# Two stacked graph attention layers: one F32 product a head for layer 0's scores, and two steps of value products in one bank

## The chip, the cores and the metric

The kernel runs on one core of a Trainium2 chip. The metric is the device time of the whole program in microseconds (us). Before the change it is 1596.66 us, the median of three runs (1596.43 to 1599.52).

A core has a matrix engine (PE in the profile's rows, with PEld for its weight loads), VectorE (DVE), ScalarE (ACT), GpSimd (POOL) and SyncE (SP), which issues the DMAs. The engines run side by side, each takes its instructions in the order in which the kernel issued them, and they wait for one another by semaphores. PE writes into PSUM, which has eight banks of 128 partitions by 512 F32 values.

## The reference

The input is 16 graphs of 512 tokens with 256 features, and a boolean adjacency of 512 by 512 for each. There are two layers, each added to its input:

```
h = max(layernorm(x), 0);  x = x + layer0(h, adj)
h = max(layernorm(x), 0);  x = x + layer1(h, adj)

layer 0 (4 heads of 64 features):
  q, k, v = h @ Wq, h @ Wk, h @ Wv
  attn = softmax(where(adj, q k^T / 8, -max))
  out  = (attn v) @ Wo + bo

layer 1 (8 heads of 32 features), m = h @ map_w^T + map_b:
  cos  = normalised m against itself, set to 0 where adj is true
  p    = softmax(where(adj, -1e10, (q k^T) / sqrt(32))), q and k from m
  a    = (cos > 0.1) * p
  out  = relu((a @ values) @ gcn_W^T / (rowsum(a) + 1))
```

Everything is F32. The softmax has 512 columns, so one score tile of 128 queries by 512 keys fills one PSUM bank.

## The kernel before, in words

**Units.** A unit is one tile of 128 query rows of one head: kind X for layer 0 (2 heads in each half of the features, "chunk"), kind Y for layer 1 (4 heads in each half). A step is one query tile of one chunk; it has 2 X units and 4 Y units, and there are 8 steps a graph. Body k of the program handles the X units of graph k+1 and the Y units of graph k-1 side by side. A full body has 48 slots, 6 a step in the order Y0 Y1 X0 X1 Y2 Y3. The bodies at the head of the program hold X units alone, those at its end Y units alone.

**The order of each engine** is written out by hand in a plan. In slot a, PE makes the scores of the slot's unit (for X the two heads together, at X0), then the cosines of the Y unit of slot a-2, then the transposes of the weights of the unit of slot a-5 (`LAG_TURN`, line 35), then the slot's "fills". A fill is a product into one of two work banks (`WORK_BANKS`, line 32): projections, transposes, or the products with values. Of each fill, the bank comes free when ACT or DVE has copied it out, and the fill after next waits for that (`take_work`, line 456). The lists `FILLS` and `HEAD_FILLS` say in which slot each stands.

**The path of a unit.** PE writes scores to one of four score banks. DVE adds the mask and takes the row minimum (line 645). ACT takes the exponential and the row sum (line 777). For Y, DVE selects by the cosine (line 657). For X, DVE inverts the sum (line 653) and POOL multiplies (line 954). PE transposes the 128x512 weights in four pieces (line 444). ACT copies them from a turn bank to the ring `prob_t` of 9 places (`TURN_RING`, line 31; line 786). PE multiplies with the values (`times_values`, lines 505 to 528), 7 slots behind the last unit of the step (`LAG_PV`).

**Layer 0's scores.** The projections q0 and k0 are kept as two F32R parts each, a rounded high part and a remainder (`q0_parts`, `k0_parts`). After the fill, ACT copies the bank to a staging buffer (line 823) and POOL makes the high part (line 901) and the low part (line 903). Of the 64 fills of q0 and k0, 11 at the head of the program are split by DVE straight from the bank (lines 706 and 712). The score of one head is then the sum of four F32R products of 64 rows (lines 475 to 481), issued in turns for head 0 and head 1, whose rows are the lower and upper half of the array.

**The products with values.** One fill "pv" a step. It uses 256 of the bank's 512 columns: 128 for X, 128 for Y. Its matmuls have 32 weight columns (a quarter of the array's width, written "128*32" in the rows), four of them side by side. ACT copies the result to `o_t` (line 799), as one copy of 128x256.

Of the kernel before, what the change touches and what calls it, by code (L numbers as in the profile page):

```python
# [13 lines left out]
P = 128  # L14
# [10 lines left out]
STEPS = 8  # L25
# [5 lines left out]
TURN_RING = 9  # L31
# [3 lines left out]
LAG_COS, LAG_SELECT, LAG_TURN, LAG_PV = 2, 2, 5, 7  # L35
# [60 lines left out]
SPLIT_BY_DVE = ("h0_turn", "q0", "k0", "fold")  # L96
SPLIT_TASKS = ("h0_turn", "q0", "k0", "h1_turn", "q1", "k1", "n_turn")
# [17 lines left out]
class Plan:  # L115


    def __init__(self, graphs):
# [27 lines left out]
        for k in self.bodies:  # L146
            for task, g, part, s in HEAD_FILLS.get(k, ()):
                self.fills[self.slot(k, s)].append((task, g, part))
            for task, g, part, s in HEAD_STEPS.get(k, ()):
                self.steps[self.slot(k, s)].append((task, g, part))  # L150
            if k not in HEAD_SLOTS:
                for task, ahead, part, s in FILLS:
                    if 0 <= k + ahead < graphs:
                        self.fills[self.slot(k, s)].append((task, k + ahead, part))
                for task, ahead, part, s in STEPS_AT:
                    if 0 <= k + ahead < graphs:
                        self.steps[self.slot(k, s)].append((task, k + ahead, part))
            for step in range(STEPS):
                if (k, step) in ended:
                    self.fills[ended[k, step] + LAG_PV].append(("pv", k, step))  # L160
# [3 lines left out]
        self.split_by_dve = {t: n for n, t in enumerate(t for t in self.by_bank if t in early)}  # L164
        self.bank_no = {t: n for n, t in enumerate(self.by_bank)}
# [12 lines left out]
        for t in self.by_bank:  # L178
            engine = "dve" if t in self.split_by_dve else EMPTIES.get(t[0], "act")
            emptied[engine] += 1  # L180
            self.out[t] = engine, emptied[engine]
# [15 lines left out]
    def slot(self, k, s):  # L197
        return self.first[k] + s

# [13 lines left out]
def attention_layers(nc, x, adj, wq, wk, wv, wo, bo, map_w, map_rows, map_b, map_b_cols,  # L213
# [17 lines left out]
    with ctx:  # L231
# [23 lines left out]
        q0_parts, k0_parts = sb("q0_parts", [P, DC, 2, tokens], F32R), sb("k0_parts", [P, DC, 2, tokens], F32R)  # L255
# [80 lines left out]
        def parts_of(task, part):  # L336
# [6 lines left out]
            if task in ("q0", "k0"):  # L343
                dst = q0_parts if task == "q0" else k0_parts
                return dst[:, part, 0, :], dst[:, part, 1, :]
# [96 lines left out]
        def _(pe):  # L442
# [24 lines left out]
            def scores(u):  # L467
# [3 lines left out]
                if u.kind == "X":  # L471
                    if u.tile == 0:
                        wait_parted(pe, "q0", u.graph, u.chunk)
                        wait_parted(pe, "k0", u.graph, u.chunk)
                    for n, (a, b) in enumerate(((0, 0), (0, 1), (1, 0), (1, 1))):
                        for v, dst in zip(pair, banks):
                            rows = slice(D0 * v.j, D0 * v.j + D0)
                            made = nc.tensor.matmul(dst[:, :], q0_parts[rows, u.chunk, a, q], k0_parts[rows, u.chunk, b, :],  # L478
                                                    start=n == 0, stop=n == 3)
                            if n == 3:  # L480
                                made.then_inc(scores_ready, 1)
# [23 lines left out]
            def times_values(dst, k, step):  # L505
# [6 lines left out]
                if step == 0 and ys:  # L512
                    wait_out(pe, "mv", k - 1, QT - 1)
                for c in range(QT):
                    for u in xs:

                        for i in range(0, D0, D1):
                            last = nc.tensor.matmul(dst[D0 * u.j + i:D0 * u.j + i + D1, 0:P],  # L518
# [3 lines left out]
                for c in range(QT):  # L522
                    for u in ys:
                        last = nc.tensor.matmul(dst[D1 * u.j:D1 * u.j + D1, P:2 * P],  # L524
# [56 lines left out]
            def fill(key):  # L581
                task, g, part = key
                dst = take_work(key)
                if task == "pv":
                    last = times_values(dst, g, part)
                elif task in ("fold", "fold_bias"):
                    last = fold(dst, part)
                else:
                    await_operands(task, g, part)
# [44 lines left out]
        def _(dve):  # L634
# [56 lines left out]
            def empty(key):  # L691
# [6 lines left out]
                elif task == "fold_bias":  # L698
                    nc.vector.tensor_tensor(qk_b_cols[:, :], src[:, 0:2 * DC], qk_b_cols[:, :], ALU.add).then_inc(emptied, 1)
                elif key in plan.split_by_dve:  # L700
# [65 lines left out]
        def _(act):  # L766
# [13 lines left out]
            def copy_turned(u):  # L780
                act.wait_ge(turned, u.n + 1)
                if u.n >= TURN_RING:
                    old = plan.units[u.n - TURN_RING]
                    body = old.graph - 1 if old.kind == "X" else old.graph + 1
                    act.wait_ge(bank_filled, plan.bank_no["pv", body, old.step] + 1)
# [3 lines left out]
            def empty(key):  # L789
# [3 lines left out]
                if task == "pv":  # L793
# [3 lines left out]
                               t * P:(t + 1) * P]  # L797
                    cols = src[:, 0 if has_x else P:2 * P if has_y else P]
                    nc.scalar.copy(rows, cols.rearrange("p (w q) -> p w q", q=P)).then_inc(emptied, 1)
                elif task == "v0":  # L800
                    nc.scalar.copy(v0[:, 2 * part:2 * part + 2, :],
                                   src[:, :].rearrange("p (t d) -> p t d", t=2)).then_inc(emptied, 1)
                else:
# [201 lines left out]
```

## Time and profile before

| | us |
|---|---|
| median of three runs | 1596.66 |
| the profiled execution | 1601.45 |
| its span, first to last instruction | 1599.7 |
| PE busy | 1495.7 (94%) |
| ACT busy | 1135.4 (71%) |
| DVE busy | 1094.4 (68%) |
| POOL busy | 991.6 (62%) |
| chain that ended last: PE, POOL, ACT | 57%, 22%, 10% |

The mean granted clock of PE is 0.993 of full speed. A body in the middle takes about 96 us; the stretch of full bodies runs from about 142 to 1440 us. In the rows, the shape behind a matmul such as 64*128 is rows by columns of the weights, and "64x512" is what streams through them. A matmul's duration holds its way through the array as well as its streaming, so consecutive ones overlap; the distance between two starts is what one costs. Where a timeline row holds several instructions ("x8"), its first number is the start of the first, its second the time until the end of the last.

### The profile page before, as it was taken

What the parts mean: (1) busy time and instruction counts of PE and PEld (TensorE: products, weight loads), DVE (VectorE), ACT (ScalarE), POOL (GpSimd) and SP (SyncE); (2) the same over time, 40 slices, a digit from 0 to 9 for tenths busy, and PEclk for the clock granted to TensorE, in tenths of its full rate; (3) what the DMA queues carried; (4) which work ended last, traced back from release to release, by engine and by line L of the source; (5) the groups of instructions that cost most, each with busy time, mean ns of one, the idle gap of its engine ahead of it and who ended that gap; (6) DMA issues with size and microseconds to landing.
All of it is one profiled execution on the core that took longest, in us unless ns stands there. A gap on an engine that the chain in (4) does not pass through costs nothing.

```text
span 1599.7 us, 43839 instructions
## 1 busy us (share of the span) xinstructions
PE 1495.7 (94%) x15660; PEld 1179.7 (74%) x15660; DVE 1094.4 (68%) x3423; ACT 1135.4 (71%) x2696; POOL 991.6 (62%) x1298
## 2 busy tenths in 40 slices
PE   6988999999999999999999999999999999999897
PEld 5766778777777777778777777777778777777765
DVE  5535767667577776767667577676767667577787
ACT  3543777777767777777777777777777777778587
POOL 3566774857667575774847667575774847664520
PEclk9999999999999999999999999999999999999999
DMA  4004323242222333233233212333223233213250
GB/s 132 15 15 169 114 111 121 110 146 112 98 72 106 146 120 116 71 120 118 108 146 115 108 58 106 146 120 119 77 114 117 107 146 117 107 37 137 96 224 15
DMA packets 88965, 173.25 MB, mean 108 GB/s; under 512 B 12464, under 2 KB 55984, under 8 KB 88752
## 3 DMA queue, kind: packets, MB, share of 16 engines
q1 hardware_dynamic: 88752, 170.46, 28.6%
q8 instruction: 128, 2.10, 0.6%
q14 instruction: 85, 0.70, 0.1%
HBM read 27.81 MB, written 8.39 MB: 23 GB/s over the span
## 4 chain that ended last, share of the span: by engine, by line
PE 57%; POOL 22%; ACT 10%; issue 8%; DVE 2%; DMA 0%; POOLq 0%; DVEq 0%; ACTq 0%
PE work L464 14%; PE turn L444 13%; PE score L478 7%; ACT prob L777 5%; PE score L490 5%; PE work L518 4%; PE score L485 4%; POOL parts L903 4%; POOL prob L954 4%; PE work L602 4%; PE work L524 4%; POOL inv_norm L931 3%; PE work L444 3%; POOL parts L901 2%; POOL h_low L903 2%
## 5 line engine op out<-in xcount | busy, mean ns | idle before, releaser
L645 DVE CUSTOM_DVE_ANT_0 prob<-score,mask_sb 128x512 f32<-128x512 f32 x768 | 522.3, 683 | 338.1 <-PE score L485 209.4
L786 ACT COPY prob_t<-turn 128x512 f32<-128x512 f32 x768 | 448.0, 585 | 281.9 <-PE turn L444 279.8
L777 ACT ACTIVATE prob<-prob,row_min 128x512 f32<-128x512 f32 x768 | 561.4, 731 | 112.6 <-DVE row_min L645 108.4
L444 PE MATMUL turn<-ident,prob 128*128 128x128 f32 x3072 | 467.6, 275 | 55.0 <-POOL prob L954 39.2
L444 PEld LDWEIGHTS turn<-ident,prob 128*128 128x128 f32 x3072 | 370.2, 140 | 168.0 <-POOL prob L954 60.7
L657 DVE SCALAR_TENSOR_TENSOR prob<-score,prob 128x512 f32<-128x512 f32 x512 | 350.7, 687 | 8.0 <-PE score L490 4.0
L954 POOL TENSOR_SCALAR prob<-prob,sum 128x512 f32<-128x512 f32 x256 | 177.5, 696 | 103.1 <-DVE sum L653 94.7
L485 PE MATMUL score<-stacks 128*128 128x512 f32 x512 | 236.9, 463 | 1.2 <-DVE row_min L645 1.1
L490 PE MATMUL score<-stacks 128*128 128x512 f32 x512 | 219.8, 437 | 0.9 <-DVE prob L657 0.7
L478 PE MATMUL score<-k_parts,q_parts 64*128 64x512 f32 x1024 | 153.9, 419 | 1.6 <-DVE k_parts L712 1.6
L777 ACT ACTIVATION_READ_ACCUMULATOR prob<-prob,row_min 128x1 f32 x768 | 150.4, 196 | 0.0
L518 PE MATMUL work<-prob_t,v_sb 128*32 128x128 f32 x4096 | 139.3, 277 | 4.4 <-ACT stage L818 4.4
L524 PE MATMUL work<-prob_t,tok_v 128*32 128x128 f32 x4096 | 135.7, 273 | 0.8 <-ACT prob_t L786 0.8
L490 PEld LDWEIGHTS score<-stacks 128*128 128x128 f32 x512 | 96.7, 189 | 47.6 <-issue 41.0
L518 PEld LDWEIGHTS work<-prob_t,v_sb 128*32 128x32 f32 x4096 | 104.6, 110 | 28.5 <-issue 18.6
L478 PEld LDWEIGHTS score<-k_parts,q_parts 64*128 64x128 f32 x1024 | 87.4, 185 | 45.8 <-issue 34.0
L485 PEld LDWEIGHTS score<-stacks 128*128 128x128 f32 x512 | 96.6, 189 | 32.0 <-issue 21.8
L854 POOL TENSOR_SCALAR minus_mean<-mean_var 128x2 f32<-128x2 f32 x64 | 12.3, 192 | 173.1 <-DVE mean_var L675 172.8
L524 PEld LDWEIGHTS work<-prob_t,tok_v 128*32 128x32 f32 x4096 | 113.2, 110 | 3.5 <-issue 3.5
L464 PE MATMUL work<-h_high,q_w 128*128 128x512 f32 x256 | 98.3, 425 | 11.8 <-POOL h_low L903 7.3
L464 PE MATMUL work<-h_high,k_w 128*128 128x512 f32 x256 | 97.3, 421 | 0.0
L931 POOL TENSOR_TENSOR inv_norm<-norm,minus_half 128x16 f32<-128x16 f32 x32 | 93.8, 2930 | 2.7
(107 smaller groups left out, 2219.5 us busy)
## 6 DMA issues: line engine op xcount, KB each, us to landing
stacks<-parts SPq DMA_DIRECT2D x384, 256.0 KB, 2.5
stacks<-parts SPq DMA_DIRECT2D x256, 128.0 KB, 2.5
tok<-x_dram SPq DMA_DIRECT2D x16, 512.0 KB, 3.5
adj_raw<-adj_dram SPq DMA_DIRECT2D x32, 256.0 KB, 4.7
x_kept<-x_dram SPq DMA_DIRECT2D x16, 512.0 KB, 4.1
out_dram<-x_kept SPq DMA_DIRECT2D x16, 512.0 KB, 2.9
tok_v<-wq_dram SPq DMA_DIRECT2D x1, 256.0 KB, 4.1
tok_v<-wk_dram SPq DMA_DIRECT2D x1, 256.0 KB, 4.9
```

The lines of the kernel that those rows point to most:

```text
L444: return nc.tensor.transpose(dst, src, ident[:, :])
L464: made = nc.tensor.matmul(dst, stat[a], mov[b], start=first and n == 0, stop=last and n == 2)
L478: made = nc.tensor.matmul(dst[:, :], q0_parts[rows, u.chunk, a, q], k0_parts[rows, u.chunk, b, :], start=n == 0, stop=n == 3)
L485: nc.tensor.matmul(banks[0][:, :], stacks[:, u.chunk, u.j, STACK_Q, q], stacks[:, u.chunk, u.j, STACK_K, :], start=True, stop=True).then_i ...
L490: nc.tensor.matmul(dst[:, :], stacks[:, u.chunk, u.j, STACK_NS, u.tile * P:(u.tile + 1) * P], stacks[:, u.chunk, u.j, STACK_NM, :], start= ...
L518: last = nc.tensor.matmul(dst[D0 * u.j + i:D0 * u.j + i + D1, 0:P], v0[:, c, u.head * D0 + i:u.head * D0 + i + D1], prob_t[:, u.n % TURN_R ...
L524: last = nc.tensor.matmul(dst[D1 * u.j:D1 * u.j + D1, P:2 * P], v1[u.graph % 2][:, c, u.head * D1:(u.head + 1) * D1], prob_t[:, u.n % TURN ...
L645: nc.vector.tensor_tensor_reduce(out=prob[:, r, :], in0=score_bank[plan.score_ring[u.n] % SCORE_BANKS][:, :], in1=(mask0, mask1)[layer][:, ...
L657: nc.vector.scalar_tensor_tensor(out=prob[:, r, :], in0=score_bank[plan.cos_ring[u.nth] % SCORE_BANKS][:, :], scalar=COS_MIN, in1=prob[:, ...
L777: nc.scalar.activation(prob[:, r, :], prob[:, r, :], ACT.Exp, bias=row_min[:, r:r + 1], scale=-1.0, accum_out=total).then_inc(exped, 1)
L786: nc.scalar.copy(prob_t[:, u.n % TURN_RING].rearrange("p c q -> p (c q)"), turn_bank[u.n % 2][:, :]).then_inc(turn_copied, 1)
L954: nc.gpsimd.tensor_scalar(prob[:, r, :], prob[:, r, :], sum0[:, col:col + 1], 1.0, ALU.mult, ALU.mult).then_inc(normed, 1)
```

## The change

There are three parts.

The q0 and k0 fills are copied whole, by ACT (DVE for the 11 at the head) to `q0` and `k0`, in F32. The score of a head is one F32 product.

Fills with values are made once for two steps: the four column ranges of the bank are X of the first and second step, then Y of the first and second step. ACT copies all 512 columns at once. `LAG_PV` goes from 7 to 6, counted from the last unit of the second step, and the ring of transposed weights goes from 9 to 13 places.

Two fills move by one slot: the third "mv" from 17 to 16 and the second "k1" from 29 to 30.

```diff
-TURN_RING = 9
+TURN_RING = 13
...
-LAG_COS, LAG_SELECT, LAG_TURN, LAG_PV = 2, 2, 5, 7
+LAG_COS, LAG_SELECT, LAG_TURN = 2, 2, 5
+
+LAG_PV, PV_STEPS = 6, 2
...
-SPLIT_BY_DVE = ("h0_turn", "q0", "k0", "fold")
-SPLIT_TASKS = ("h0_turn", "q0", "k0", "h1_turn", "q1", "k1", "n_turn")
+SPLIT_BY_DVE = ("h0_turn", "fold")
+SPLIT_TASKS = ("h0_turn", "h1_turn", "q1", "k1", "n_turn")
+
+WHOLE_TASKS = ("q0", "k0")
...
-            for step in range(STEPS):
+            for step in range(PV_STEPS - 1, STEPS, PV_STEPS):
                 if (k, step) in ended:
                     self.fills[ended[k, step] + LAG_PV].append(("pv", k, step))
...
-        q0_parts, k0_parts = sb("q0_parts", [P, DC, 2, tokens], F32R), sb("k0_parts", [P, DC, 2, tokens], F32R)
+        q0, k0 = sb("q0_sb", [P, DC, tokens]), sb("k0_sb", [P, DC, tokens])
...
-                        wait_parted(pe, "q0", u.graph, u.chunk)
-                        wait_parted(pe, "k0", u.graph, u.chunk)
-                    for n, (a, b) in enumerate(((0, 0), (0, 1), (1, 0), (1, 1))):
-                        for v, dst in zip(pair, banks):
-                            rows = slice(D0 * v.j, D0 * v.j + D0)
-                            made = nc.tensor.matmul(dst[:, :], q0_parts[rows, u.chunk, a, q], k0_parts[rows, u.chunk, b, :],
-                                                    start=n == 0, stop=n == 3)
-                            if n == 3:
-                                made.then_inc(scores_ready, 1)
+                        wait_out(pe, "q0", u.graph, u.chunk)
+                        wait_out(pe, "k0", u.graph, u.chunk)
+                    for v, dst in zip(pair, banks):
+                        rows = slice(D0 * v.j, D0 * v.j + D0)
+                        nc.tensor.matmul(dst[:, :], q0[rows, u.chunk, q], k0[rows, u.chunk, :],
+                                         start=True, stop=True).then_inc(scores_ready, 1)
...
+                x_col = step % PV_STEPS * P
+                y_col = PV_STEPS * P + x_col
...
                 if task == "pv":
-                    last = times_values(dst, g, part)
+                    for n in range(PV_STEPS):
+                        last = times_values(dst, g, part + 1 - PV_STEPS + n)
...
+                elif key in plan.whole_by_dve:
+                    nc.vector.tensor_copy((q0 if task == "q0" else k0)[:, part, :], src[:, :]).then_inc(emptied, 1)
...
-                    old = plan.units[u.n - TURN_RING]
-                    body = old.graph - 1 if old.kind == "X" else old.graph + 1
-                    act.wait_ge(bank_filled, plan.bank_no["pv", body, old.step] + 1)
+                    act.wait_ge(bank_filled, plan.bank_no[plan.pv_of(plan.units[u.n - TURN_RING])] + 1)
...
-                               t * P:(t + 1) * P]
-                    cols = src[:, 0 if has_x else P:2 * P if has_y else P]
-                    nc.scalar.copy(rows, cols.rearrange("p (w q) -> p w q", q=P)).then_inc(emptied, 1)
+                               (t + 1 - PV_STEPS) * P:(t + 1) * P]
+                    cols = src[:, :].rearrange("p (w q) -> p w q", q=PV_STEPS * P)[:, 0 if has_x else 1:2 if has_y else 1]
+                    nc.scalar.copy(rows, cols).then_inc(emptied, 1)
...
+                elif task in WHOLE_TASKS:
+                    nc.scalar.copy((q0 if task == "q0" else k0)[:, part, :], src[:, :]).then_inc(emptied, 1)
```

## Rows read from the trace of the kernel before

**Rows 1.** The page: busy time of each engine, share of the span.
```profile
PE 1495.7 (94%) x15660; PEld 1179.7 (74%) x15660; DVE 1094.4 (68%) x3423; ACT 1135.4 (71%) x2696; POOL 991.6 (62%) x1298
```

**Rows 2.** Windows: full bodies, then twelve slots of one; columns as PE, PEld, DVE, ACT, POOL.
```profile
142.00:1440.00 1298.00, 1239.38 (x13122) 984.61 (x13123) 900.36 (x2854) 957.93 (x2267) 869.22 (x1125) 1.00 0.30 111
...
1081.90:1104.00 22.10, 20.97 (x229) 16.18 (x229) 14.19 (x50) 16.20 (x41) 16.00 (x22) 1.00 0.21 80
```

**Rows 3.** Groups by line and form: busy us, mean ns, idle before, releasers.
```profile
L478 PE MATMUL score<-k_parts,q_parts 64*128 64x512 f32 x1024 | 153.9, 419 | 1.6 <-DVE k_parts L712 1.6
L518 PE MATMUL work<-prob_t,v_sb 128*32 128x128 f32 x4096 | 139.3, 277 | 4.4 <-ACT stage L818 4.4
...
L799 ACT COPY o_t<-work 128x256 f32<-128x256 f32 x112 | 42.0, 375 | 10.4 <-PE work L524 10.4
...
L901 POOL CAST k_parts<-stage 128x512 fp32r<-128x512 f32 x27 | 16.5, 612 | 23.5 <-ACT stage L823 23.5
```

**Rows 4.** PE's timeline, one visit to layer 0's scores: start us, us.
```profile
702.65 1.20 PE L478 MATMUL score<-k_parts,q_parts 64*128 64x512 f32 x8
703.78 0.50 PE L490 MATMUL score<-stacks 128*128 128x512 f32 x1
```

**Rows 5.** PE's timeline, F32 products of 256 columns.
```profile
705.17 1.89 PE L602 MATMUL work<-wo_sb,o_t 128*128 128x256 f32 x8
706.72 0.59 PE L490 MATMUL score<-stacks 128*128 128x512 f32 x1
```

**Rows 6.** PE's timeline, one fill with values and its neighbours.
```profile
710.78 0.60 PE L444 MATMUL turn<-ident,prob 128*128 128x128 f32 x4
711.30 1.08 PE L518 MATMUL work<-prob_t,v_sb 128*32 128x128 f32 x32
712.20 1.06 PE L524 MATMUL work<-prob_t,tok_v 128*32 128x128 f32 x32
713.19 0.50 PE L485 MATMUL score<-stacks 128*128 128x512 f32 x1
713.53 0.39 PE L490 MATMUL score<-stacks 128*128 128x512 f32 x1
```

**Rows 7.** PE's timeline, transposes and scores with no fill between.
```profile
707.14 0.60 PE L444 MATMUL turn<-ident,prob 128*128 128x128 f32 x4
707.50 0.48 PE L485 MATMUL score<-stacks 128*128 128x512 f32 x1
707.82 0.60 PE L444 MATMUL turn<-ident,prob 128*128 128x128 f32 x4
```

**Rows 8.** Timelines of POOL and PE behind the splits of k0.
```profile
1081.81 1.29 POOL L903 TENSOR_TENSOR k_parts<-stage,k_parts 128x512 fp32r<-128x512 f32 x1
...
1085.00 0.70 POOL L954 TENSOR_SCALAR prob<-prob,sum 128x512 f32<-128x512 f32 x1
...
1084.94 0.39 PE L490 MATMUL score<-stacks 128*128 128x512 f32 x1
1085.75 0.66 PE L444 MATMUL turn<-ident,prob 128*128 128x128 f32 x4 [0.41 <-POOL prob L954]
...
1087.46 0.50 PE L490 MATMUL score<-stacks 128*128 128x512 f32 x1
1088.36 0.33 PE L444 MATMUL turn<-ident,prob 128*128 128x128 f32 x1 [0.40 <-POOL prob L954]
```

**Rows 9.** Timelines of ACT and PE, copies of transposed weights beside the next transposes.
```profile
1057.30 0.60 PE L444 MATMUL turn<-ident,prob 128*128 128x128 f32 x4
1057.51 0.60 ACT L786 COPY prob_t<-turn 128x512 f32<-128x512 f32 x1
...
1102.68 0.57 ACT L786 COPY prob_t<-turn 128x512 f32<-128x512 f32 x1
1103.40 0.63 PE L444 MATMUL turn<-ident,prob 128*128 128x128 f32 x4 [0.31 <-ACT prob_t L786]
1103.86 0.58 ACT L786 COPY prob_t<-turn 128x512 f32<-128x512 f32 x1
```

More of the change, by code:

```diff
@@ L164, in __init__ @@
         self.split_by_dve = {t: n for n, t in enumerate(t for t in self.by_bank if t in early)}
+        self.whole_by_dve = {(task, g, part) for here in HEAD_FILLS.values() for task, g, part, _ in here if task in WHOLE_TASKS}
         self.bank_no = {t: n for n, t in enumerate(self.by_bank)}
@@ L178, in __init__ @@
         for t in self.by_bank:
-            engine = "dve" if t in self.split_by_dve else EMPTIES.get(t[0], "act")
+            engine = "dve" if t in self.split_by_dve or t in self.whole_by_dve else EMPTIES.get(t[0], "act")
             emptied[engine] += 1
@@ L198, in slot, with pv_of @@
         return self.first[k] + s
+    def pv_of(self, u):
+        return "pv", u.graph - 1 if u.kind == "X" else u.graph + 1, u.step // PV_STEPS * PV_STEPS + PV_STEPS - 1
     def lagged(self, a, lag):
@@ L342, in parts_of @@
                 return h_high[:, part, :], h_low[:, part, :]
-            if task in ("q0", "k0"):
-                dst = q0_parts if task == "q0" else k0_parts
-                return dst[:, part, 0, :], dst[:, part, 1, :]
             which = ("q1", "n_turn", "k1").index(task)
@@ L517, in times_values @@
                         for i in range(0, D0, D1):
-                            last = nc.tensor.matmul(dst[D0 * u.j + i:D0 * u.j + i + D1, 0:P],
+                            last = nc.tensor.matmul(dst[D0 * u.j + i:D0 * u.j + i + D1, x_col:x_col + P],
                                                     v0[:, c, u.head * D0 + i:u.head * D0 + i + D1],
@@ L523, in times_values @@
                     for u in ys:
-                        last = nc.tensor.matmul(dst[D1 * u.j:D1 * u.j + D1, P:2 * P],
+                        last = nc.tensor.matmul(dst[D1 * u.j:D1 * u.j + D1, y_col:y_col + P],
                                                 v1[u.graph % 2][:, c, u.head * D1:(u.head + 1) * D1],
```

4 rows, old and new, of the table FILLS are left out of this document.

## The prediction

> **What bounds the kernel now.** I read the page's busy times first: PE 94% of the span, no other engine above 71% [rows 1]. The windows by stage say that this is no average over unlike stages: in the full bodies PE is busy 1239 of 1298 us, ACT 958, DVE 900, POOL 869 [rows 2]. So in the stretch that makes up four fifths of the program the time is what PE issues, plus the few us in which it waits. Then I went to PE's own timeline, because busy time of overlapping matmuls is no price: a price is the distance from one start to the next.
>
> Two kinds of time on PE are not streaming. One is where the shape of the weights changes. Between plain transposes and plain scores the starts are close: the transposes' last start is 0.27 before their end, at 707.47, L485 follows 0.03 later and the next instruction 0.32 after that, 0.35 in all [rows 7]. Around a fill with values the same passage is 711.11 (last transpose start) to 711.30, 0.19 where one such transpose streams in 0.11, and at the far end the last L524 start is 712.99, L485 comes at 713.19 and the next at 713.53, 0.54 in all [rows 6]. The other is waiting: for POOL's normalised weights, 0.4 us of array idleness twice in one body behind the splits [rows 8], and for ACT's copy out of a turn bank, 0.31 [rows 9].
>
> **Part one: layer 0's scores.** Now one visit is four pairs of F32R products and takes 703.78 - 702.65 = 1.13 us until the next product [rows 4]. The trace of before shows no F32 product of 64 rows, so I put it together from neighbours. An F32 call appears as two records: L518 has 4096 for the 2048 calls of its loops [rows 3]. Eight records of 256 columns take 706.72 - 705.17 less the 0.03 of the passage, over seven distances 0.217 [rows 5]; of 512 columns, 0.43. Two heads side by side are then two rounds of 0.43. The last round's distance to the next product adds the passage of about 0.09 (0.19 - 0.11 above), and the first round about 0.02. Sum 0.43 + 0.02 + 0.43 + 0.09 = 0.97 or 0.98 against 1.13: 0.15 gained a visit, and there are 16 graphs x 8 steps = 128 visits: 19 us.
>
> That rests on the two heads running side by side though each call's two records stand behind one another in program order. The fill with values is the nearest row: its calls are issued in the same manner, record by record, to four column quarters. 32 records take 712.20 - 711.30 = 0.90 us, so eight records (four calls) take 0.225, two streams of 0.109 [rows 6]. Had each second record held up the next call, four calls would have taken at least four streams, 0.44, and the group 1.74. So in that direction of the array a record waiting for its own quarter does not block others. No row shows this for upper and lower half. Bounds: full concurrency, 19 us gained; the blocking order, three rounds of 0.43, 1.41 us a visit, 0.28 x 128 = 36 us lost; no concurrency, four rounds, 1.84 a visit, 91 us lost. I take the first, the nearest row.
>
> A page speaks against this. The Trainium skill, TensorE: Matmul & The Clock Gate, section Part 3 on packing small matmuls, holds that matmuls are a strict queue, in order at start and end. By that rule the blocking order would hold and the change would lose there. The row above (0.90 us where 1.74 would follow) is at odds with it, and I give it the chance of a rival below.
>
> **Part two: the splits.** POOL loses a cast (0.61 us, [rows 3]) and a subtraction (1.29 us, [rows 8]) for 53 of the 64 fills of q0 and k0; ACT's copy of each stays, only to another place. POOL is not the bound, so nothing is gained from its sum; it is gained where PE waits behind a split. In one body the k0 split at 1081.81 stands in the row of splits ahead of the multiply at 1085.00, and PE's transposes come at 1085.75, which is 0.58 later than L490's 0.23 after 1084.94; the second case is 1088.36 - 1087.46 - 0.23 = 0.67 [rows 8]. The removed q0 and k0 splits are 3.8 us of that queue, more than both together, so 1.25 us a body goes: over 14 full bodies 17 us. Bounds 0 (something else is as late) and 17; I take 14. At the head, DVE makes one pass over a bank where it made two, ahead of the first scores: 1 to 2 us.
>
> **Part three: values for two steps.** There are 144 fills with values now (18 bodies by 8 steps), 72 afterwards; each visit dropped saves both passages: 0.19 - 0.11 = 0.08 at the entry, 0.02 in the first round, 0.54 - 0.35 = 0.19 at the exit, 0.29 to 0.31. 72 x 0.3 = 22 us, of which some 19 us lie where PE is the bound. The streaming is the same. ACT empties 72 banks of 512 columns where it emptied 144; half of the 112 copies of 0.375 us [rows 3] is 21 us less, against 0.21 more for each of the wider ones (0.58 for 512 columns, [rows 9]), 12 us. ACT is under the bound, so I count nothing.
>
> What is new is a wait. The fill now comes 6 slots behind the last unit, right behind the next unit's transposes, and needs ACT's copy of the last unit. Before, another slot's scores and transposes lay between. Four places a body have this fill. In the order of before, at the unit that ends a pair, the copy ends 1104.44, is seen 0.15 later (1102.68 + 0.57 to 1103.40), while PE's last transpose start is 1103.76 and the fill could start 0.2 later: a wait of 0.63. In the second place it is 1058.11 + 0.15 - 1057.83 = 0.43 [rows 9]. For the two others I count 0.2 together, an estimate below both rows. That is 1.25 us a body, 17 us in 14 bodies. Behind the waiting fill on PE stand the next slot's scores, on which DVE and through it ACT depend. Bounds: 0, as POOL and ACT arrive sooner, and 1.25 + 0.6 a body, if all four are like the worst, 35 us. I take 17. A part comes back: PE's wait of 0.31 for the copy at 1103.40's like, one transpose after the fill, is covered by a fill twice as long: 4 us.
>
> Then the fill is twice as long, 3.8 us in which no new scores come. DVE and ACT have two slots of work on hand, 2.4 to 3 us, so they idle about a us more. In the twelve slots from 1081.90 DVE is busy 14.2 and ACT 16.2 of 22.1 us [rows 2], so they catch up before PE waits, with little to spare since this stretch holds few other fills. I count 0.4 us a body, 6 us; bounds 0 and 3 us a body.
>
> The two moved fills and the ring of 13 cost nothing: a copy into the ring's place of 13 units ago comes, in PE's order, only after the fill that frees it, and the move is covered by the slots around it. If the cover is gone, each is a wait for a work bank of less than 0.7 us a body.
>
> **Sum.** -19 (scores) -14 (POOL) -1.5 (head) -19 (passages) +17 (new wait) -4 +6 = -35, and some of the shorter visits let PE reach other waits (ACT, layer norm) sooner, which I price at nothing since the makers of these waits start from PE's results too. The profiled execution took 1601.45, 1.75 over its span; it becomes 1566. The median of before is 4.8 below that execution, so 1561 in its terms; I say 1560.
>
> **Rivals.**
> - *The heads block each other* (or run one after another): 1560 + 19 + 36 = 1615, and 1670 without any concurrency. For it: no row shows halves with F32 calls in this order. Against it: the quarters of the array [rows 6]. Slower than before; without the 19 us the other terms leave 16 of gain, 0.13 a visit, so it decides once a visit takes over 1.13 + 0.13 = 1.26 us. Chance 0.12.
> - *DVE and ACT starve behind the long fill.* Each of the 56 long fills then ends in a wait of PE of 0.7 us or more in the next slots, 35 to 40 us, which eats the gain: 1590 to 1600. For it: ACT 73% busy in the last twelve slots. Against it: the lags of 5 slots. Chance 0.10.
> - *The new wait is smaller than I count,* since ACT, rid of an emptying and of its delays behind POOL, copies at once, and all POOL waits go: 1560 - 15 - 5 = 1540. Chance 0.25.
> - *PE's passages don't shrink,* as the array pays per fill of 64 matmuls rather than per visit: 1580. Against it: the 0.19 and 0.54 stand at the ends only. Chance 0.05.
>
> The forecast's own case, 1550 to 1572, has 0.48. The range is 1535 to 1598, which leaves out the blocking rival and a piece at either end. A measurement of this kernel tells 0.2% (3 us) from nothing. Faster by more: 0.48 + 0.25 + 0.05 and half of the starving case, 0.83; within: 0.04; slower: 0.13.
>
> **What would show it.** A visit to layer 0's scores of 0.98 us between its first start and the next product, with two starts a few ns apart per round: right; 1.4 or 1.8: the rival. Half as many visits of L518 and L524, each near 3.8 us, with the same passages at both ends. POOL's busy time lower by 53 x 1.9 = 100 us and no PE wait behind L954 at the place of rows 8. PE waiting for ACT ahead of L518 near 1.2 us a body. Wrong: PE's busy time unchanged, or its waits on DVE or ACT behind the fills growing by more than 1 us each.

## The result, and the profile after

| | before | after |
|---|---|---|
| median, us | 1597.01 | 1678.43 |
| lowest and highest | 1596.43 to 1599.52 | 1674.52 to 1691.35 |
| profiled execution | 1601.45 | 1691.35 |
| its span | 1599.7 | 1689.6 |
| mean granted clock of PE | 0.993 | 0.966 |

The changed kernel is 5.2% slower: ratio 1.052, interval 1.046 to 1.058. The forecast was 1560 with a range to 1598. The profiled execution of after is the longest of its four; the other three have clocks of 0.975 to 0.977 and 1675 to 1681 us, so the differences below are read a body at a time, and what they give to the clock is more than in the other three.

First the page of after: engines, and PE's clock, whose digits are tenths of full speed in 40 slices of the span.

```profile
PE 1506.7 (89%) x15148; PEld 1157.0 (68%) x15148; DVE 1089.0 (64%) x3412; ACT 1139.0 (67%) x2624; POOL 891.0 (53%) x1192
...
PEclk9989899998999989999899999999999999999999
```

The windows of its full bodies, with the columns of [rows 2]:

```profile
150.00:1520.00 1370.00, 1238.54 (x12525) 954.17 (x12524) 889.17 (x2804) 947.78 (x2182) 755.57 (x998) 0.97 0.28 103
```

Against [rows 1] POOL lost 100.6 us of work, as the removed splits say, and PE 512 instructions. In the full bodies PE is busy 1238.54 of 1370 us, 90.4%, where [rows 2] had 95.5%. It does not have more to do, it stands still; and the mean clock, 1.00 throughout these bodies before, is 0.97.

The waits say for whom (engine, line, whom it waited for: us in total, times, longest). Lines of after are shifted: L450 are the transposes (444 before), L962 POOL's multiply (954), L911 the subtraction of a split (903), L470 a projection (464).

```profile
PEld turn L450 <- POOL prob L962: 111.4, 62, 5.5
PE turn L450 <- POOL prob L962: 85.4, 42, 5.3
PE work L470 <- POOL h_low L911: 37.4, 28, 1.4
PE turn L450 <- ACT prob_t L792: 18.4, 43, 0.6
```

Before, the first two were 60.7 and 39.2 and the third 7.8. An engine with 100 us less work is waited for about twice as long.

**Where in a body.** From one body to the next, at the same unit's transposes, it is 95.90 us before and 102.70 after, on the average of twelve bodies. I took from PE's records every distance between two starts that is more than 0.25 us over the streaming of the first, and put it to its slot. Ordinary passages are smaller; distances that were long only because of half speed are left out of the rows and stand below them:

| PE in slot waits for | before | after |
|---|---|---|
| 12 to 14: a fill or transposes, for ACT or POOL | 0.51 | 0.95 |
| 14: first mv, for POOL's split of h1 | - | 1.52 |
| 25: transposes, for POOL | 1.32 | 3.41 |
| 32: transposes, for POOL | 0.69 | - |
| 36, 37: transposes, for ACT and POOL | 0.68 | 1.92 |
| 37: q0, for POOL's split of h0 | 0.73 | 1.51 |
| 43, 44: transposes, behind the k0 split | 1.26 | - |
| 49: transposes, for POOL | - | 1.69 |
| 5, 6: transposes, for ACT | 0.86 | 0.59 |
| sum | 6.05 | 11.59 |
| time at half clock | 0.0 | 6.8 |

The waits are 5.5 longer, the passages and scores shorter by 1.8 (below), and the rest of the 6.80 between the bodies, 3.1 us, is put down to half speed, which lasts 6.8 us in a body on the average (half of that would be 3.4). The trace tells the two apart by itself: two bodies, from 977 to 1076 us and from 1280 to 1380, hold no stretch at half speed, and they last 99.8 us each. So without half speed a body is 3.9 us longer than before, where the table and the gains give 5.5 - 1.8 = 3.7, and half speed takes 2.9 on the average. The slots with the new or longer waits are 14, 25, 37 and 49 (slot 49 of a body is slot 1 of the next). One-step fills with values stood in slots 6, 12, 18, 24, 30, 36, 42 and 48. The two-step fills, in 5, 17, 29 and 41, stand beside every second one of them; where 12, 24, 36 and 48 were, one or two slots ahead of those waits, there is nothing.

**The largest of them.** PE's and POOL's timelines of before, around slots 21 to 25 of the body that starts near 1007:

```profile
1043.68 0.39 PE L464 MATMUL work<-h_high,q_w 128*128 128x512 f32 x1
...
1047.63 1.08 PE L518 MATMUL work<-prob_t,v_sb 128*32 128x128 f32 x32
1048.53 1.06 PE L524 MATMUL work<-prob_t,tok_v 128*32 128x128 f32 x32
...
1049.86 0.40 PE L490 MATMUL score<-stacks 128*128 128x512 f32 x1
1051.40 0.66 PE L444 MATMUL turn<-ident,prob 128*128 128x128 f32 x4 [1.15 <-POOL prob L954]
...
1045.18 0.61 POOL L901 CAST parts<-stage 128x512 fp32r<-128x512 f32 x1 [3.76 <-ACT stage L821]
...
1047.62 2.94 POOL L931 TENSOR_TENSOR inv_norm<-norm,minus_half 128x16 f32<-128x16 f32 x1
1050.64 0.70 POOL L954 TENSOR_SCALAR prob<-prob,sum 128x512 f32<-128x512 f32 x1
```

And of after, the same place of another body:

```profile
692.07 0.39 PE L470 MATMUL work<-h_high,q_w 128*128 128x512 f32 x1
...
696.17 0.39 PE L493 MATMUL score<-stacks 128*128 128x512 f32 x1
699.79 0.66 PE L450 MATMUL turn<-ident,prob 128*128 128x128 f32 x4 [3.23 <-POOL prob L962]
...
693.58 0.61 POOL L909 CAST parts<-stage 128x512 fp32r<-128x512 f32 x1 [3.68 <-ACT stage L829]
694.27 1.30 POOL L911 TENSOR_TENSOR parts<-stage,parts 128x512 fp32r<-128x512 f32 x1
695.66 0.27 POOL L936 TENSOR_SCALAR norm<-norm 128x16 f32<-128x16 f32 x1
696.01 2.93 POOL L939 TENSOR_TENSOR inv_norm<-norm,minus_half 128x16 f32<-128x16 f32 x1
699.04 0.70 POOL L962 TENSOR_SCALAR prob<-prob,sum 128x512 f32<-128x512 f32 x1
```

POOL's queue starts when ACT has copied the q1 product and runs through the split, the norms and the power to the multiply that PE's transposes need. From q1's last matmul start to the multiply's end it is 699.74 - 692.07 = 7.67 us; before it is 1051.34 - 1043.68 = 7.66. This chain did not change. What changed is what PE has to do meanwhile: from q1's last start to the last score before the transposes, 1049.86 - 1043.68 = 6.18 before and 696.17 - 692.07 = 4.10 after. The 2.08 between them is the fill with values, and the wait grew by 3.41 - 1.32 = 2.09.

The windows of after right before and right behind that wait's end (columns as before; the eighth number is PE's granted clock) show the second price.

```profile
696.00:699.80 3.80, 0.57 (x4) 0.14 (x3) 2.00 (x8) 1.65 (x4) 3.69 (x3) 1.00 0.09 30
700.30:704.10 3.80, 3.80 (x15) 2.26 (x14) 1.94 (x6) 1.75 (x4) 2.96 (x4) 0.57 0.00 0
```

PE did 0.57 us in the first 3.80, and then worked through the next 3.80 at 0.57 of full speed on the average, which is the lower level of 1.2 GHz for most of it and 2.4 for the rest. The Trainium skill, TensorE: Matmul & The Clock Gate, Part 1, describes this gate, an array left idle being clocked at half rate when work comes back; this trace agrees. Not every such wait has that price: the wait of slot 25 is 3.4 us in each of the 14 full bodies, and half speed follows it in 12 of them. What decides that was not tested.

### The profile page after: what moved, and what is told of

Read it like the earlier page. It is cut to its first block, busy times and chain, and to the rows that moved or that the text cites. A ratio compares the mean times of both kernels' runs of the same rounds, so it can differ in the third digit from the quotient of the medians.

```text
span 1689.6 us, 42497 instructions
## 1 busy us (share of the span) xinstructions
PE 1506.7 (89%) x15148; PEld 1157.0 (68%) x15148; DVE 1089.0 (64%) x3412; ACT 1139.0 (67%) x2624; POOL 891.0 (53%) x1192
## 4 chain that ended last, share of the span: by engine, by line
PE 69%; POOL 16%; issue 5%; ACT 5%; DVE 3%; DMA 0%; POOLq 0%; DVEq 0%; ACTq 0%
PE work L470 16%; PE turn L450 14%; PE score L483 8%; PE work L523 7%; PE work L529 7%; PE score L493 6%; PE score L488 4%; POOL h_low L911 4%; PE work L450 3%; PE work L608 3%; POOL inv_norm L939 3%; ACT prob L785 3%; POOL prob L962 2%; POOL h_high L909 2%; POOL parts L911 1%
## 5 line engine op out<-in xcount | busy, mean ns | idle before, releaser
L450 PE MATMUL turn<-ident,prob 128*128 128x128 f32 x3072 | 476.5, 279 | 106.7 <-POOL prob L962 85.4
L450 PEld LDWEIGHTS turn<-ident,prob 128*128 128x128 f32 x3072 | 378.4, 143 | 227.0 <-POOL prob L962 111.4
L962 POOL TENSOR_SCALAR prob<-prob,sum 128x512 f32<-128x512 f32 x256 | 177.2, 696 | 183.3 <-DVE sum L659 175.1
L488 PE MATMUL score<-stacks 128*128 128x512 f32 x512 | 236.2, 462 | 2.1 <-DVE row_min L651 1.8
L493 PE MATMUL score<-stacks 128*128 128x512 f32 x512 | 230.3, 453 | 3.3 <-DVE prob L663 1.7
L493 PEld LDWEIGHTS score<-stacks 128*128 128x128 f32 x512 | 99.8, 195 | 107.7 <-issue 83.0
L483 PE MATMUL score<-k_sb,q_sb 64*128 64x512 f32 x512 | 155.7, 687 | 0.9 <-DVE k_sb L707 0.9
L523 PE MATMUL work<-prob_t,v_sb 128*32 128x128 f32 x4096 | 135.9, 275 | 0.0
L470 PE MATMUL work<-h_high,q_w 128*128 128x512 f32 x256 | 107.1, 461 | 21.6 <-POOL h_low L911 17.5
L523 PEld LDWEIGHTS work<-prob_t,v_sb 128*32 128x32 f32 x4096 | 109.5, 110 | 11.3 <-issue 10.6
L488 PEld LDWEIGHTS score<-stacks 128*128 128x128 f32 x512 | 97.0, 189 | 23.6 <-issue 12.5
L470 PE MATMUL work<-mv_w,h_high 128*128 128x512 f32 x256 | 85.7, 416 | 23.5 <-POOL h_low L911 19.9
L470 PE MATMUL work<-h_high,k_w 128*128 128x512 f32 x256 | 95.6, 414 | 0.0
```

The source lines that it names most:

```text
L450: return nc.tensor.transpose(dst, src, ident[:, :])
L470: made = nc.tensor.matmul(dst, stat[a], mov[b], start=first and n == 0, stop=last and n == 2)
L483: nc.tensor.matmul(dst[:, :], q0[rows, u.chunk, q], k0[rows, u.chunk, :], start=True, stop=True).then_inc(scores_ready, 1)
L488: nc.tensor.matmul(banks[0][:, :], stacks[:, u.chunk, u.j, STACK_Q, q], stacks[:, u.chunk, u.j, STACK_K, :], start=True, stop=True).then_i ...
L493: nc.tensor.matmul(dst[:, :], stacks[:, u.chunk, u.j, STACK_NS, u.tile * P:(u.tile + 1) * P], stacks[:, u.chunk, u.j, STACK_NM, :], start= ...
L962: nc.gpsimd.tensor_scalar(prob[:, r, :], prob[:, r, :], sum0[:, col:col + 1], 1.0, ALU.mult, ALU.mult).then_inc(normed, 1)
```

## The experiments

Theory C, for cover: the one-step fills with values were the work on PE that went on while POOL worked through its chains of fixed length; take four of them away and PE waits there, and the waits cost the clock. Rivals: F, the F32 score products lower the clock or cost the time themselves; S, DVE and ACT starve behind a fill twice as long.

**The scores alone.** The kernel before with the q0, k0 and score parts of the change; one-step fills 7 slots behind and a ring of 9, as before.

```diff
-                    for n, (a, b) in enumerate(((0, 0), (0, 1), (1, 0), (1, 1))):
-                        for v, dst in zip(pair, banks):
...
+                    for v, dst in zip(pair, banks):
+                        nc.tensor.matmul(dst[:, :], q0[rows, u.chunk, q], k0[rows, u.chunk, :], start=True, stop=True)
```

> Only layer 0's scores are changed (one F32 product a head, q0 and k0 kept whole); the products with values stay one fill a step, 7 slots behind. Theory C (lost cover: the two-step fills no longer stand between a fill and what POOL makes of it): this kernel is faster than before, about 1575 us (1560 to 1590): a visit to the scores 1.06 instead of 1.13 us is 9 us, PE's waits behind the k0 splits in slots 43 and 44 (0.58 + 0.68 a body) go, and PE's clock stays near 0.99. Theory F (the F32 score products themselves are what lowers the clock and costs the time): 1620 to 1680 us with the clock under 0.98.

Measured: 1567.90 us, ratio 0.982 (0.980 to 0.984), clock 0.993. A body is 94.13 us. The waits in slots 43 and 44 are gone, the others are those of before (slot 25: 1.32). Theory C holds and F falls: this part of the change is a gain of 1.8%.

**Four products in the changed kernel.**

```diff
-        q0, k0 = sb("q0_sb", [P, DC, tokens]), sb("k0_sb", [P, DC, tokens])
+        q0, k0 = sb("q0_sb", [P, DC, tokens], F32R), sb("k0_sb", [P, DC, tokens], F32R)
...
+                    for n in range(4):
                         for v, dst in zip(pair, banks):
```

> The changed kernel, but a head's score is four F32R products of 64 rows as before, all four from the same rounded q0 and k0 (so the scores are not the reference's); two-step fills and all else as changed. Theory C: the time of the changed kernel plus some 8 us, 1675 to 1695, with the same waits in slots 14, 25, 37 and 49. Theory F: the time falls to 1600 or less and the clock comes back to 0.99.

Measured: 1690.80, ratio 1.059 (1.056 to 1.061), clock 0.967, a body 102.91 us, waits in slots 14, 25, 37 and 49 of 1.51, 3.40, 2.75 and 1.68. F falls from its other side.

**Products that nobody reads, inside the waits.**

```diff
+            def idle_products(dst, count):
+                for _ in range(count):
+                    nc.tensor.matmul(dst[:, :], v0_w[:, 0, 0, 0:P], v0_w[:, 0].rearrange("p c n -> p (c n)"), ...)
...
+                if u.kind == "X" and u.graph >= 2 and (u.step, u.j) in ((3, 0), (5, 0), (7, 0)):
+                    idle_products(turn_bank[u.n % 2], {3: 13, 5: 4, 7: 6}[u.step])
```

> The changed kernel plus products that nobody reads (128x512, F32R, 0.23 us each) right ahead of PE's waits in each full body: 6 ahead of the first mv (slot 14), 13 ahead of the transposes of slot 25, 4 and 6 ahead of q0 and 6 ahead of slot 49's: about 35 a body, 8 us of added streaming. Theory C with the clock as a second cost: the products run inside waits that are there anyhow, so the time does not rise; the clock stays up and the time falls by what half speed cost, about 3 us a body, to 1635 to 1655. Rival (PE is bound by its own stream here, or the clock falls for another reason): the time rises by 8 us a body, to about 1780, or does not move.

Measured: 1662.34, ratio 1.040 (1.038 to 1.042), clock 0.992. PE was given 8 us more to do in each body and the kernel became 16 us faster than the changed one; a body is 100.45 us for 102.70, with no time at half clock. It is less than I expected (1635 to 1655). The body of the profiled executions is 2.25 us shorter instead of 3, which would be 31 us; the 16 us are between the medians, and the profiled execution of the changed kernel is 13 us above its median, with the lowest clock of the four. The waits and the clock are told apart by it: with the clock back and the waits of slots 14, 25, 37 and 49 filled, the kernel is still 4% slower than before, so the larger part of the loss is waiting itself.

**A short step in POOL's chain.**

```diff
                     nc.gpsimd.tensor_tensor(inv_norm[:, half], norm2[:, half], minus_half[:, :],
-                                            ALU.pow).then_inc(inv_norm_ready, 1)
+                                            ALU.mult).then_inc(inv_norm_ready, 1)
```

> The changed kernel with POOL's power over the norms (2.93 us, twice a body) replaced by a multiply of the same size, so the cosines are not the reference's. Theory C: the wait at slot 25 (3.41 us a body) shrinks to about 0.8 and the half-speed stretch behind it goes, 4 us a body, 1615 to 1635 in all; the waits in slots 14, 37 and 49 stay. Theory S (DVE and ACT idle behind the long fill and are what is late): the wait at slot 25 stays over 2 us and the time within 10 us of the changed kernel's.

Measured: 1620.40, ratio 1.014 (1.012 to 1.016), clock 0.982. The wait at slot 25 is 0.68 for 3.41, the others stand as they were, a body is 98.14 us, 4.6 less. With S the wait at 25 would have stayed. It is POOL's chain that is waited for there, not DVE or ACT behind the long fill.

**Less work at the covering place.** The sharpest test of C: in the kernel with the scores alone, three quarters of the products of slot 24 are left out in full bodies.

```diff
+                parts_made = 1 if 1 <= k <= LAST - 1 and step == 2 else QT
-                for c in range(QT):
+                for c in range(parts_made):
```

> Layer 0's scores as changed, one fill with values a step; but in full bodies the fill of step 2 (slot 24) makes only the first quarter of its products, so its sums are not the reference's. That takes 1.33 us of streaming off PE in each of 14 bodies, 19 us, and changes nothing else. Theory C: this fill is what covers POOL's split and power ahead of the transposes of slot 25, so the wait there grows from 1.32 to about 2.65 us and the time stays at that of the kernel with the scores alone, 1562 to 1572. Rival (PE's stream sets the time there): 1545 to 1553.

Measured: 1589.34 us, ratio 0.994 (0.993 to 0.995), where the kernel with all the products has 0.982. Removing 19 us of matmuls made it 21 us slower. PE's timelines, first with all products, then with a quarter:

```profile
836.13 1.08 PE L514 MATMUL work<-prob_t,v_sb 128*32 128x128 f32 x32
837.03 1.06 PE L520 MATMUL work<-prob_t,tok_v 128*32 128x128 f32 x32
838.02 0.50 PE L481 MATMUL score<-stacks 128*128 128x512 f32 x1
838.35 0.40 PE L486 MATMUL score<-stacks 128*128 128x512 f32 x1
839.88 0.66 PE L443 MATMUL turn<-ident,prob 128*128 128x128 f32 x4 [1.13 <-POOL prob L954]
840.46 1.13 PE L476 MATMUL score<-k_sb,q_sb 64*128 64x512 f32 x4
```

```profile
844.47 0.42 PE L515 MATMUL work<-prob_t,v_sb 128*32 128x128 f32 x8
844.71 0.40 PE L521 MATMUL work<-prob_t,tok_v 128*32 128x128 f32 x8
845.04 0.50 PE L481 MATMUL score<-stacks 128*128 128x512 f32 x1
845.38 0.39 PE L486 MATMUL score<-stacks 128*128 128x512 f32 x1
848.21 1.11 PE L443 MATMUL turn<-ident,prob 128*128 128x128 f32 x4 [2.44 <-POOL prob L955]
849.26 2.08 PE L476 MATMUL score<-k_sb,q_sb 64*128 64x512 f32 x4
```

The fill shrank from 838.02 - 836.13 = 1.89 to 0.57, by 1.32; the wait grew by 2.44 - 1.13 = 1.31. So the work was worth nothing in time, by itself. Then the four transposes take 1.11 for 0.66 and the score visit 2.08 for 1.13: the clock has fallen, for 3.4 us in 13 of the 14 full bodies. I had expected no change in the total; the 21 us come with the clock. The first full body shows it: its wait is 2.6 us too, no half speed follows, and it lasts 93.71 us with a quarter of the products and 93.72 with all of them; the twelve bodies behind it last 95.58 and 94.13 on the average.

**The wait for ACT's copy.** The changed kernel with one-step fills, still 6 slots behind.

```diff
-LAG_PV, PV_STEPS = 6, 2
+LAG_PV, PV_STEPS = 6, 1
...
-                    self.fills[ended[k, step] + LAG_PV].append(("pv", k, step))
+                    self.fills[ended[k, step] + LAG_PV + (k in HEAD_SLOTS)].append(("pv", k, step))
```

> The changed kernel with one-step fills again, 6 slots behind the last unit in full bodies (it was 7), 7 in the others, ring of 13 places. It tests the wait for ACT's copy that the prediction priced at 0.17 to 0.63 us a fill. If that term was right, eight such waits a body make it slower than the kernel with the scores alone (1567.9) by 20 to 35 us. Theory C says that the fills are again between the other fills and POOL's work, so near 1570; the changed kernel's trace shows no wait over 0.25 us ahead of a fill with values.

Measured: 1586.12, ratio 0.993 (0.992 to 0.995). It is 18 us slower than the scores alone, a little less than the 20 at which the range for the wait began, and not near the 1570 that I gave theory C here. Against that kernel the ring and the two moved fills differ too. The waits of this kernel hold lines that those of after, down to 5 us, do not:

```profile
PE work L523 <- ACT prob_t L792: 26.3, 43, 1.0
PE work L523 <- ACT stage L826: 16.9, 14, 1.2
```

The first is the wait for ACT's copy, 1.9 us a body at three of the eight fills; the second is for a work bank, at the fill that stands behind h1's transposes of slots 10 and 11. So one slot less of lag has its price. In the changed kernel it was not paid, because there the two steps of a fill stand one behind the other and the last unit is asked for only ahead of the second step's products (`times_values` waits once a step). PE's and ACT's timelines of after:

```profile
707.75 1.08 PE L523 MATMUL work<-prob_t,v_sb 128*32 128x128 f32 x32
...
709.53 1.06 PE L523 MATMUL work<-prob_t,v_sb 128*32 128x128 f32 x32
...
707.19 0.59 ACT L792 COPY prob_t<-turn 128x512 f32<-128x512 f32 x1
```

The copy of the last unit ends at 707.78, behind the fill's start at 707.75, and is needed at 709.53. At the four places of a body the copy ends between 1.38 us ahead of the fill's start and 0.49 behind it. With the 0.15 until it is seen, the latest place is late by the 0.63 that I had counted for the worst, and 1.78 us of products covered it.

The run says something of cover as well. It has the small pieces where the changed kernel has them, and differs from it only in the fills with values. The waits of slots 14 and 49 are gone, the wait of slot 25 is 1.28 us as before the change and that of q0 in slot 37 is 0.37, the clock is 0.994 to 0.996, and the time goes from 1678 to 1586.

**Cover restored.** Both with the changed scores, the first with two-step fills, the second with one-step fills. The same pieces are moved in both.

```diff
-    ("finish", -2, 1, 9), ... ("mv", 0, 0, 14), ("mv", 0, 1, 15), ("mv", 0, 2, 16), ("mv", 0, 3, 19),
+    ("finish", -2, 1, 12), ... ("mv", 0, 0, 15), ("mv", 0, 1, 16), ("mv", 0, 2, 18), ("mv", 0, 3, 19),
-    ("n_turn", 0, 0, 26), ("q1", 0, 1, 27), ("k1", 0, 1, 30), ("finish", -1, 0, 32), ... ("q0", 2, 0, 37)
+    ("q1", 0, 1, 26), ("n_turn", 0, 0, 28), ("k1", 0, 1, 30), ... ("finish", -1, 0, 35), ("q0", 2, 0, 38)
...
-    ("m_norms", 0, 1, 21), ("n_scale", 0, 1, 22), ("ln0_apply", 2, 1, 28), ("add_bo", 1, 0, 32), ("ln1_apply", 1, 0, 45)
+    ("m_norms", 0, 1, 23), ("n_scale", 0, 1, 24), ("ln0_apply", 2, 1, 29), ("add_bo", 1, 0, 41), ("ln1_apply", 1, 0, 47)
```

> The changed kernel, two-step fills and all, with only the order of a full body's small pieces changed, so that something stands again between each fill and what POOL makes of it, and POOL's multiplies stand ahead of its long pieces: mv one slot later (15, 16, 18, 19), the second norms at slot 23 instead of 21, n_turn at 28, finish at 12 and 35, q0 at 38, the bias add at 41, the second layer norm's apply at 47. Theory C (lost cover): the waits in slots 14, 25, 37 and 49 shrink from 9.4 us a body to under 4, the clock returns to about 0.99, and the time is 1560 to 1600. Rival (the length of the fill itself starves DVE and ACT, or costs the clock): it stays over 1640.

> Layer 0's scores as changed, one fill with values a step as before, and the same moves of the small pieces as in the kernel with two-step fills and moves. Theory C: waits of 4.9 us a body fall to 2 or 3, so 1535 to 1560 us. Against the kernel with two-step fills and the same moves it shows what pairing is worth once cover is there: pairing should win by its passages, 1.2 us a body or 17 us, if nothing else speaks against it.

Measured: two-step 1582.39, ratio 0.990 (0.988 to 0.992), clock 0.990; one-step 1544.44, ratio 0.967 (0.965 to 0.968). The two-step kernel came back by 96 us through the order of small pieces alone, with its long fills untouched: S falls as the main cause. Many pieces move at once here, so the run does not say what each move gave. Its waits are 6.27 us a body for 11.59. The other expectation failed: pairing does not win. Without its waits a two-step body is 94.69 - 6.27 = 88.42 us and a one-step body 92.26 - 2.82 = 89.44, so pairing does save 1.0 us a body, or 1.3 without the 0.6 us at half clock that the two-step body still holds (an estimate, at half of them); it then pays 3.4 us more in waits.

**Two more orders for two-step fills.** Both start from the two-step kernel just shown. One moves n_turn to 31 with seven other pieces, one only n_turn to 30 and k1 to 31; the lines are the second's against that kernel.

```diff
-("n_turn", 0, 0, 28), ("k1", 0, 1, 30),
+("n_turn", 0, 0, 30), ("k1", 0, 1, 31),
```

> Two-step fills with the moved pieces, and moved once more: n_turn to 31 and k1 to 32 (behind the long fill of slot 29), the two h0 turns to 34 and 35 so that POOL multiplies first, finish to 37, q0 and k0 to 39 and 40, the other n_turn to 42. Theory C: the 2.0 us wait at slot 28 and the 1.7 us at 37 and 38 go, 3 us a body or more: 1540 to 1560. Rival (what remains comes of the fill's length): within 10 us of 1582.

> The first kernel with two-step fills and moved pieces, with only n_turn and the second k1 behind the long fill of slot 29 (30 and 31 instead of 28 and 30). The 2.0 us wait at slot 28 should go, 28 us in all: 1550 to 1560, if nothing else takes its place. If pairing is worth its passages (1.2 us a body), this comes near the best kernel with one-step fills (1534.6) only where its own waits are no longer than that one's; it says whether pairing pays by anything at all here. Rival (every long stretch without a fill with values opens another wait): 1570 or more.

Measured: 1610.04 (ratio 1.006, 1.004 to 1.008) and 1594.15 (0.997, 0.995 to 0.998). Both miss: the 2.0 us at slot 28 went, and 3.4 and 2.1 us appeared in slot 43. POOL's and PE's timelines of the second:

```profile
878.56 0.61 POOL L909 CAST parts<-q_whole 128x512 fp32r<-128x512 f32 x1 [6.79 <-DMA stacks<-parts]
...
882.43 0.69 POOL L962 TENSOR_SCALAR prob<-prob,sum 128x512 f32<-128x512 f32 x1
...
883.18 0.66 PE L450 MATMUL turn<-ident,prob 128*128 128x128 f32 x4 [1.69 <-POOL prob L962]
```

n_turn's split releases the stack DMAs, and the next split of q1 may not overwrite their source. With n_turn later, POOL stands 6.79 us, until a DMA has landed, and its multiply is behind. Over the whole run POOL's waits for these DMAs are 118.1 us, where the first two-step order has 26.7. Whether a further order would let two-step fills win was not tried.

**The best kernel.** The one-step kernel above with finish back at 9.

```diff
-("finish", -2, 1, 12)
+("finish", -2, 1, 9)
```

> The best so far, one-step fills with the moved pieces, with finish back from slot 12 to 9, as there it shares its slot with a fill with values and PE waits 1.18 us for a bank's copy. Expected: 0.5 to 0.7 us a body less, 1535 to 1540 us; no change if another wait takes its place.

Measured: 1534.64 us, ratio 0.960 (0.958 to 0.961), 4% faster than before and 8.6% faster than the changed kernel. Its full bodies, windows with the same columns:

```profile
150.00:1400.00 1250.00, 1232.33 (x12921) 951.81 (x12919) 894.02 (x2876) 977.97 (x2301) 766.84 (x1014) 1.00 0.32 117
```

PE is busy 98.6% there against 95.5% in [rows 2], and 2.3 us a body of waits are left.

## Why the prediction was wrong, point by point

**The step that failed** is in part three: "The streaming is the same" was followed by the length of the fill alone, priced at 0.4 us a body for DVE's and ACT's idling, with bounds 0 and 3. The term lacked the other half of every move: the fills of slots 12, 24, 36 and 48 left their places, and what they had hidden was not asked. Against my +0.4 a body, the waits of slots 14, 25, 36 with 37, and 49 grew by 1.52 + 2.09 + 2.02 + 1.69 = 7.3 us (the 5.5 in all are net of the waits that went), and half clock took some 3 us more. The rows needed were before me: [rows 8] named POOL as late, and the page showed the POOL waits. I asked of each existing wait whether the change removes it, and not which chains were covered just well enough. The sentence on the two moved fills, "the move is covered by the slots around it", looked at single slots in the same way, but it holds: the one-step kernel with the lag of 6 has both moves and no wait at slots 16 and 30.

**Scores.** The two heads do run side by side: a visit of after costs 715.84 - 714.78.

```profile
714.78 1.13 PE L483 MATMUL score<-k_sb,q_sb 64*128 64x512 f32 x4
715.84 0.50 PE L493 MATMUL score<-stacks 128*128 128x512 f32 x1
```

1.06 us against the 0.98 of the forecast and 1.13 before [rows 4]. The records of the two heads start 6 or 7 ns apart, so the blocking rival fell; that its 1670 without any concurrency lies near the measured time is chance. The Trainium skill, TensorE: Matmul & The Clock Gate, Part 3, has matmuls as a strict queue, from which the prediction worked out 1.41 for a visit if each call's two records stand together. The visit took 1.06, so the blocking did not occur; whether the queue is passed, or the records of the two calls stand in turns in it, no trace here shows. What was off is the size: the second round starts 0.53 after the first, where I had 0.45, so 0.07 was gained a visit, 9 us in all, not 19.

**Splits.** The waits of slots 43 and 44 went as said (1.26 us a body), and POOL's sum fell by 100.6 us. In the kernel with the scores alone this term and the last give the body's 1.77 us. In the changed kernel the two waits are gone as well, but the chain ahead of slot 25 holds no split of q0 or k0, and so did not get shorter.

**Passages.** They stand at both ends of a visit to the values, and there are 72 visits. PE's timeline of after:

```profile
707.23 0.60 PE L450 MATMUL turn<-ident,prob 128*128 128x128 f32 x4
707.75 1.08 PE L523 MATMUL work<-prob_t,v_sb 128*32 128x128 f32 x32
...
710.40 1.06 PE L529 MATMUL work<-prob_t,tok_v 128*32 128x128 f32 x32
711.39 0.50 PE L488 MATMUL score<-stacks 128*128 128x512 f32 x1
711.72 0.40 PE L493 MATMUL score<-stacks 128*128 128x512 f32 x1
```

From 707.56 (0.27 before the transposes' end) to 707.75 it is 0.19, from 711.19 to 711.72 0.53, as in [rows 6], and the visit takes 3.64. This term was right in kind and size: 1.2 us a body forecast, and 1.0 to 1.3 between the two kernels with moved pieces.

**The wait for ACT's copy** is the second step that failed: +17 us were counted and none came. The worst of the copies was as late as counted, but only the second step's products need the last one, 1.78 us behind the fill's start. The wait is real where one-step fills stand one slot nearer. As it would have made the kernel slower still, leaving it out would have moved the forecast further from the result. **Starvation** as a rival had the right sign but the wrong mechanism: its 40 us were to come of DVE and ACT behind the fill, and the short-norm run shows POOL's chain instead. **The range** ended at 1598 since the bound of 3 us a body for the long fill, 42 us, reached 1596; neither it nor any rival held the chains of POOL or a fall of the clock.

## What to carry to other kernels

Before work is moved on the engine that bounds a kernel, list the fixed chains of the others that start before the old place and end behind it, and subtract the piece from what covers each of them. Where PE waited there already, the wait grew by the whole of what was moved away (2.09 us for 2.08, 1.31 for 1.32). Merging two visits saves their passages, here 0.3 us each, and leaves a hole of a whole visit, here 1.9 us; it pays only where the hole covers nothing. And test the parts of a two-part change singly, as here one part was worth 1.8% and the other lost 7.

## What the runs showed that I had not expected

The kernel with the scores alone, whose PE is busy 94% of the span, became slower when matmuls were left out (19 us less streaming, 21 us more time). The changed kernel became faster when useless ones were put in (8 us a body more, 16 us less time in all). Both are the clock: in the first, a wait of 2.6 us, where it had been 1.3, was followed by 3.4 us at half speed in 13 of 14 bodies; in the second, full bodies held no half speed once the waits were filled.
